# Attention loop: second score pass three steps behind the first, and the turns of the queries in other steps

**Profile.** How to read it: one execution, slowest core, us unless ns; L and a number is a source line. 1 busy time by engine, 2 the same in 40 slices (tenths; PEclk the granted TensorE clock), 3 DMA queues, 4 the chain that set the end, 5 groups by cost and what they waited for, 6 DMA issues and landing times.

```text
span 371.7 us, 5661 instructions
## 1 busy us (share of the span) xinstructions
PE 310.1 (83%) x1872; PEld 209.7 (56%) x1872; DVE 243.1 (65%) x612; ACT 169.8 (46%) x335; POOL 108.7 (29%) x200
## 2 busy tenths in 40 slices
PE   3894969999999787999999999869246769999990
PEld 3443858888888554555565565446043235656550
DVE  4044599775887787687897997953877324455357
ACT  2555436343233135878778888725604012222101
POOL 3326767910270112112112110030027701333313
PEclk9997898999999996999999999969956559999995
DMA  6900000864200029962202200000002231222046
GB/s 178 360 0 0 4 0 1 351 201 100 46 1 0 0 69 414 407 105 57 58 2 60 56 2 2 1 2 0 0 19 104 76 99 49 92 86 67 26 131 235
DMA packets 18921, 32.13 MB, mean 86 GB/s; under 512 B 3886, under 2 KB 14969, under 8 KB 18255
## 3 DMA queue, kind: packets, MB, share of 16 engines
q1 hardware_dynamic: 17358, 28.12, 23.7%
q0 software_dynamic: 1536, 3.68, 2.8%
HBM read 18.54 MB, written 9.70 MB: 76 GB/s over the span
## 4 chain that ended last, share of the span: by engine, by line
PE 51%; issue 27%; DVE 11%; ACT 4%; SPq 4%; DMA 2%; POOL 1%; POOLq 0%; DVEq 0%
PE psum L1173 12%; PE psum L1390 7%; PE psum L1186 7%; PE psum L1407 4%; PE psum L1269 3%; PE psum L1282 3%; DVE mx L806 3%; PE psum L1406 3%; SPq L257 3%; PE psum L1256 2%; PE psum L1232 2%; PE psum L1372 2%; PE psum L1111 1%; DVE x L1090 1%; DMA lngb<-in_lngb 1%
## 5 line engine op out<-in xcount | busy, mean ns | idle before, releaser
L806 DVE TENSOR_REDUCE mx<-psum 128x4 f32<-128x1024 f32 x64 | 77.1, 1218 | 20.3 <-PE psum L1256 19.9
L571 ACT ACTIVATE ex<-psum 128x512 f32<-128x512 f32 x128 | 69.6, 597 | 25.6 <-PE psum L1269 25.0
L1269 PE MATMUL psum<-qT,kband 64*128 64x256 f32 x256 | 41.0, 331 | 2.6 <-ACT ex L571 2.6
L1269 PEld LDWEIGHTS psum<-qT,kband 64*128 64x128 f32 x256 | 29.5, 194 | 22.0 <-issue 10.5
L1186 PE MATMUL psum<-wd,hs 128*128 128x256 f32 x128 | 31.7, 399 | 5.7 <-DVE hs L778 3.8
L1282 PE MATMUL psum<-ex,vpack 128*32 128x256 f32 x512 | 35.6, 398 | 0.3 <-ACT ex L571 0.3
L1173 PE MATMUL psum<-xnT,wg 128*128 128x256 f32 x128 | 32.4, 398 | 0.7 <-ACT xnT L456 0.7
L1256 PE MATMUL psum<-kband,qT 64*128 64x512 f32 x128 | 29.2, 455 | 3.9 <-issue 2.3
L1186 PEld LDWEIGHTS psum<-wd,hs 128*128 128x128 f32 x128 | 24.9, 200 | 10.6 <-DVE hs L778 4.0
L1173 PE MATMUL psum<-xnT,wu 128*128 128x256 f32 x128 | 30.9, 385 | 0.0
L438 POOL DMA_INDIRECT ypair<-yb,outrow x16 | 15.6, 972 | 43.8 <-DVE yb L1022 43.8
(11 more groups left out here) (177 smaller groups left out, 557.2 us busy)
## 6 DMA issues: line engine op xcount, KB each, us to landing
wx<-in_wx SPq DMA_DIRECT2D x1, 8160.0 KB, 27.0
kband<-kT SPq DMA_DIRECT2D x64, 64.0 KB, 2.0
xbuf<-zeros SPq DMA_DIRECT2D x1, 2176.0 KB, 6.6
etok<-xbuf SPq DMA_DIRECT2D x16, 136.0 KB
ypair<-zeros SPq DMA_DIRECT2D x1, 2048.0 KB, 13.1
yg<-ypair SPq DMA_DIRECT2D x8, 256.0 KB, 4.4
x<-in_x SPq DMA_DIRECT2D x4, 256.0 KB, 3.7
wg<-in_wg SPq DMA_DIRECT2D x1, 1024.0 KB, 4.7
```

The lines of the kernel that those rows point to most:

```text
L571: nc.scalar.activation(ex[:, k % 2, 2 * u + v, :, :], bank[SCORE_BANKS[u]].rearrange("p (c t) -> p c t", c=CB), ACT.Exp, scale=float(HD) * ...
L806: V.tensor_reduce(mx[:, c, hd:hd + G], psum[:, b0:b0 + 2, :].rearrange("p u (v t) -> p (u v) t", v=2), AX.X, ALU.max).then_inc(s["max_done ...
L1269: mm = M.matmul(bank[SCORE_BANKS[u]][:, S * c:S * c + S], kband[rows, b % 2, kv, v, c * P:c * P + P], qT2[rows, kv, :], start=True, stop=True)
```

**Starting point.**

| what | before |
|---|---|
| median of 3 runs (lowest, highest) | 372.77 us (372.35, 380.33) |
| profiled execution, its time | 373.41 us |
| profiled execution, its span | 371.7 us |
| granted TensorE clock, mean | 0.911 |
| PE busy | 310.1 us (83%) |
| DVE busy | 243.1 us (65%) |
| ACT busy | 169.8 us (46%) |
| L806 DVE, row maxima, x64 | 77.1 us, 1218 ns each |
| L571 ACT, exps, x128 | 69.6 us, 597 ns each |

**Reference program.**

```python
def _L1_xattn_ref(q, k, v):            # 32 query heads, 8 kv heads, head width 8
    qh = q.reshape(B, S, KV, G, D).transpose(0, 2, 3, 1, 4)
    kh = k.reshape(B, S, KV, D).transpose(0, 2, 1, 3)
    vh = v.reshape(B, S, KV, D).transpose(0, 2, 1, 3)
    scores = jnp.einsum('bkgsd,bktd->bkgst', qh, kh) / scale
    weights = jax.nn.softmax(scores, axis=-1)
    out = jnp.einsum('bkgst,bktd->bkgsd', weights, vh)
    return out.transpose(0, 3, 1, 2, 4).reshape(B, S, E)

x = x + jnp.tanh(g_xattn[1]) * _L1_xattn_ref(_layernorm(x), ctx_512, ctx_512)
x = x + jnp.tanh(g_ffn[1]) * _L1_ffn_ref(_layernorm(x), ...)   # 16 experts, top 2, and a shared one
```

**Modification.**

`LAG` goes from 4 to 3. The second turn of a pair (with the maxima) moves from the odd step 2i+3, where it stood ahead of `pv`, to the even step 2i+2, behind `pv` and ahead of the second half of `s2`. The first turn moves from the end of the even step to the odd one, ahead of `pv`. ScalarE's copies move with them. `turn_back_step` gives the steps 7, 11, 13, 15, 19, 21, 23, 27, 29, 31, 35, 36 in place of 9, 11, 13, 17, 19, 21, 25, 27, 29, 33, 35, 37. The results `outs` get two places, the reciprocal of the denominator is taken in place, and VectorE's update of the last batch of the feed-forward comes after step 1 in place of 2.

```diff
-LAG = 4
+LAG = 3
@@ def turn_back_step(gi):
-    return (group_last(gi) + LAG + 2) // 2 * 2 + 1
+    n = group_last(gi) + LAG + 2
+    return n if n >= STEPS + LAG else n // 2 * 2 + 1
@@ scalar, attend
                 if 0 <= k < STEPS:
                     weight_exp(k, 0)
-                if n % 2 == 1 and 0 <= (n - 3) // 2 < PAIRS:
-                    q2_copy((n - 3) // 2)
+                if n % 2 == 1 and (n + 1) // 2 < PAIRS:
+                    q1_copy((n + 1) // 2)
                 if k - 1 in GROUP_AT:
                     pv_copy(GROUP_AT[k - 1])
+                if n % 2 == 0 and 0 <= (n - 2) // 2 < PAIRS:
+                    q2_copy((n - 2) // 2)
                 if 0 <= k < STEPS:
                     weight_exp(k, 1)
-                if n % 2 == 0 and n // 2 + 1 < PAIRS:
-                    q1_copy(n // 2 + 1)
@@ vector
-                V.tensor_copy(outs[:, :, :, k0:k1, :].rearrange("p c g k d -> p (c g) (k d)"),
+                V.tensor_copy(outs[:, gi // NG % 2, :, :, k0:k1, :].rearrange("p c g k d -> p (c g) (k d)"),
@@
-                    V.reciprocal(orec[:], outs[:].rearrange("p c g k d -> p (c g k) d")[:, :, HD]).then_inc(s["o_rec"], 1)
+                    den = outs[:, b % 2].rearrange("p c g k d -> p (c g k) d")[:, :, HD]
+                    V.reciprocal(den, den).then_inc(s["o_rec"], 1)
@@ vector, attend
-                b, late = divmod(n - LAG - 2 - NKV, NKV)
-                if 0 <= b < B and late < 3:
-                    steps = x3_steps(b)
-                    work += [steps[0:1], steps[1:3], steps[3:5]][late]
+                for b in range(B):
+                    late = n - 1 - turn_back_step(NG * (b + 1) - 1)
+                    if 0 <= late < 3:
+                        steps = x3_steps(b)
+                        work += [steps[0:1], steps[1:3], steps[3:5]][late]
@@
-                if n == 2:
+                if n == LAG - 2:
                     last_hidden(0)
@@ tensor, attend
                 if 0 <= k < STEPS:
                     s2(k, 0)
-                if n % 2 == 1 and 0 <= (n - 3) // 2 < PAIRS:
-                    turn_second((n - 3) // 2)
+                if n % 2 == 1 and (n + 1) // 2 < PAIRS:
+                    turn_first((n + 1) // 2)
                 if 0 <= k - 1 < STEPS:
                     pv(k - 1)
+                if n % 2 == 0 and 0 <= (n - 2) // 2 < PAIRS:
+                    turn_second((n - 2) // 2)
                 if 0 <= k < STEPS:
                     s2(k, 1)
                 if n < STEPS:
@@
                 if n in TURN_BACK_AT:
                     turn_back(TURN_BACK_AT[n])
-                if n % 2 == 0 and n // 2 + 1 < PAIRS:
-                    turn_first(n // 2 + 1)
```

More of the change, by code:

```diff
@@ L156, in build @@
         zeros, = stage(("zeros", [P, NE * CAP * XW // P], F32))
-        qpk, qT1, qT2, ex, pvT, outs, orec, osc = stage(
+        qpk, qT1, qT2, ex, pvT, outs, osc = stage(
             ("qpk", [P, CB, NKV * G, HW], F32R),
@@ L162, in build @@
             ("pvT", [P, 2, S], F32),
-            ("outs", [P, CB, G, NKV, VW], F32),
-            ("orec", [P, CB * G * NKV], F32),
+            ("outs", [P, 2, CB, G, NKV, VW], F32),
             ("osc", [P, NKV, G, HD], F32))
@@ L828, in reciprocals @@
                     dve.wait_ge(s["bt_copied"], NG * (b + 1))
-                    V.reciprocal(orec[:], outs[:].rearrange("p c g k d -> p (c g k) d")[:, :, HD]).then_inc(s["o_rec"], 1)
+                    den = outs[:, b % 2].rearrange("p c g k d -> p (c g k) d")[:, :, HD]
+                    V.reciprocal(den, den).then_inc(s["o_rec"], 1)
                 def scaled(i):
                     dve.wait_ge(s["o_rec"], b + 1)
-                    orv = orec[:].rearrange("p (c g k o) -> p c k g o", c=CB, g=G, o=1)
+                    val = outs[:, b % 2, i].rearrange("p g k d -> p k g d")
                     if i > 0:
                         dve.wait_ge(s["x3_ready"], CB * b + i)
-                    V.tensor_tensor(osc[:], outs[:, i, :, :, 0:HD].rearrange("p g k d -> p k g d"),
-                                    orv[:, i, :, :, :].to_broadcast([P, NKV, G, HD]), ALU.mult).then_inc(s["o_scaled"], 1)
+                    V.tensor_tensor(osc[:], val[:, :, :, 0:HD], val[:, :, :, HD:VW].to_broadcast([P, NKV, G, HD]),
+                                    ALU.mult).then_inc(s["o_scaled"], 1)
                 def added(i):
```

**After the run.** New time over old: 1.0406, so slower.

The changed kernel is 4.1% slower: ratio to the kernel before 1.0406, 95% interval 1.0324 to 1.0487. Its median is 390.79 us (385.74 to 398.54, 10 runs), that of before beside it 379.8 us (372.35 to 382.85, 10 runs); single runs of either kernel spread by some 3%. The ratio compares the faster runs of each kernel alone (385.74 to 390.87 us for the changed one), and the profiled execution of the changed kernel, at 394.46 us with a span of 392.7 us, is not among them. 4.1% of 372.8 us are 15.1 us.

The account below looks back on a forecast made before the run. The prediction took the attention loop of 32 steps as the bound, since everything behind it starts from its last result. Sum: 372.8 + 6.7 + 2.7 - 3.2 + 0.9 + 0.5 = 380.4, taken as 379.8 us, range 373.0 to 385.0.

Parts of the forecast that it names:

- At least 0.74 us in each of nine pairs, 6.7 us: Attention loop, pairs with a turn back and further maxima: TensorE's turn waits for the result copy, 0.74 us each, 6.7 us.
- 0.3 us in nine pairs for the exps, because ScalarE copies the queries first, 2.7 us: Same nine pairs: ScalarE's query copy delays the second half's exps, which TensorE's next second-pass product awaits; 0.3 us each, 2.7 us.
- One step less at the tail, -3.2 us: End of the attention loop: one step fewer, saving the 259.42 - 256.24 = 3.2 us it took.
- one fuller step at the head, +0.9 us: Start of the attention loop: a step of maxima alone (2.5 us) becomes a full one (3.4 us), +0.9 us.
- Two turn backs squeezed together, +0.5 us: The last two turn backs of the attention loop are squeezed together, adding 0.5 us.
- The way to a time that is not slower, that TensorE makes up for the wait in the odd step: Attention loop: waiting for the result copy costs nothing, only the shorter pipeline remains, 370.5 us; no separate chance given.

**Why the prediction was wrong.**

The direction and the main mechanism were right, the size was not: forecast 379.8 us, 1.9% or 7.0 us above the 372.8 us known then, with 385 us as the upper bound, and measured 4.1%, or 15.1 us. The sum failed in two terms: it put the granted clock at nothing, and it had the waits for the exps too small and from the wrong cause. A pair below is two steps of the loop, an odd and an even one; the result copy is VectorE's copy of the turned result out of bank 7.

**The main cause of the 4.1% is the wait of the turn with the maxima for the result copy, with the lower clock that came with it.** The turn was put ahead of the even step's last two products, while VectorE's copy out of the bank that both use came, as before, behind a maximum. TensorE then stood idle for 0.76 to 1.11 us nine times in the loop; all such waits make 8.2 us. With that one copy put ahead of the maximum, nothing else touched, the ratio to the kernel before fell from 1.0406 to 1.0052, and the loop from first to last first-pass product from 129.4 to 114.1 us.

- *At least 0.74 us in each of nine pairs, 6.7 us.* Right in mechanism and near in size: 8.2 us against 1.0 us before, so 7.2 us more. The waits of 1.1 us are in pairs where VectorE also had a residual update to do.
- *The clock, a term that the sum left out.* It took every product at its length in the trace of before, where the granted clock was 1.00 from 160 to 240 us. With the waits it was 0.90 over that stretch. With the copy put ahead of the maximum it was 1.00 again, and the loop became 15.3 us shorter where the waits themselves were 8.2 us. The other 7.1 us are what products took longer at the lower clock: TensorE's busy time for the same work fell from 114.02 to 106.36 us. In the profiled executions this is the largest term of the miss.
- *0.3 us in nine pairs for the exps, because ScalarE copies the queries first, 2.7 us.* Wrong in cause and size. The pairs took 7.2 us and not 6.8 us even with no result copy in the way, and with the query copy moved from ScalarE to VectorE they still took 7.16 us. The cause is that the first turn, the one without the maxima, left its place between two second-pass products; TensorE then comes back to the score banks before the exps are done, by 0.36 us in most pairs. With that turn back in its place as well, pairs took 6.75 us, the loop 108.1 in place of 114.1 us, and the ratio was 0.9821: 6.0 us, over twice the term. The waits for the exps that went are 4.2 us of it (5.5 to 1.3 us); the rest is not traced.
- *One step less at the tail, -3.2 us; one fuller step at the head, +0.9 us.* The tail fell from 22.2 to 18.3 us, -3.9 us. With the new order of the turns and the lag left at 4, the tail was 22.4 us and the ratio 1.0504, so the shorter lag is a gain of 1% by the tail. The head was not measured by itself.
- *Two turn backs squeezed together, +0.5 us.* The last one waited 0.62 us for the copy of the one before, inside a tail that still became shorter.
- *The way to a time that is not slower, that TensorE makes up for the wait in the odd step.* It did not: in the changed kernel a pair with the wait took 8.01 us (178.40 to 186.41), a pair without it 7.20 us (165.71 to 172.91).

The terms as the profiled executions give them are 7.2 (waits) + 7.1 (clock) + 6.0 (exps) - 3.9 (tail) = 16.4 us, and from the first first-pass product to the last `pv` product their traces show 17.0 us more. The ratio gives 15.1 us of 372.8 us. If the other terms are the same in the runs behind the ratio, 15.1 - 7.2 - 6.0 + 3.9 = 5.8 us are left there for the clock. That is an estimate: none of these runs of the changed kernel has a trace, and their mean granted clock over the whole execution, 0.892 to 0.905, is not apart from the 0.893 to 0.907 of the runs with the copy put ahead of the maximum. With the new order and the lag left at 4, the four runs lay between 393.5 and 395.8 us, and the profiled one of them, which counts in its ratio, had a clock of 0.91 from 160 to 240 us. How much of the 15.1 us the clock took stays open; that the waits and what came with them took most of it is shown by the fall of the ratio to 1.0052.

**What to carry to other kernels.**

When an instruction is moved forward in an in-order queue, look up when each thing that it waits for was ready at the new place, buffer releases too, and move the release forward with it: one copy of 0.38 us in another place was worth 3.5% here. An instruction that moves away leaves a gap as well; if it was hiding another engine's latency, its old place will wait. Short waits of TensorE can cost more than their own length: here, in the profiled execution, 8.2 us of waits came with products that took 7.1 us longer at the lower clock.

**What the runs showed of the hardware.**

From 160 us on, TensorE's granted clock fell in the loop of the changed kernel although TensorE was never idle there for more than about 1.1 us at a time. Without the waits (the kernel before, the changed one with its result copy earlier, and that with the first turn back in its place too) the clock stayed at the upper level, 2.4 GHz, from 160 to 240 us. With them (the changed kernel in two profiles, and the new order of the turns with the old lag) it fell to 1.2 GHz for single stretches, one of them some 10 us long: a granted clock of 0.55 over 231.1 to 242.4 us. After five of the nine waits in the loop it did not fall. The length of the wait does not tell them apart: it fell after one of 0.76 us and not after one of 0.93 us. In the two profiles of the changed kernel it fell at the same places of the loop; why at these and not at the others is open. The Trainium skill, "TensorE: Matmul & The Clock Gate", section "A second HAM failure mode: psum-queue depth-cycling", tells of a kernel whose TensorE idles briefly between groups of matmuls and so keeps going back and forth between the two clock levels. These traces agree: waits of 0.76 to 1.11 us with a clock of 0.90 to 0.92, and 1.00 in the same window once they were gone.
